# First relation layer emptied by ScalarE, bases combined by column halves, rounding rests on VectorE in a fixed order

### Which function is being tuned?

```python
for l in range(3):                                    # block L2
    h_self = h
    fwd_neigh = _mean_agg(h, src, dst, n) @ W_fwd[l].T
    bwd_neigh = _mean_agg(h, dst, src, n) @ W_bwd[l].T
    cat = jnp.concatenate((h_self, fwd_neigh, bwd_neigh), axis=1)
    h = jax.nn.relu(cat @ W_self[l].T)
...
def rgcn_gate_layer(x, row, col, edge_type, basis, att, gate_w, root, bias):   # block L3
    w = jnp.einsum('rb,bio->rio', att, basis)         # 2 relations, 30 bases of 512 x 512
    x_j = x[col]
    for r in range(NUM_RELATIONS):
        gate = jax.nn.sigmoid(x_j @ gate_w[r, :, 0])
        msgs.append(gate[:, None] * x_j @ w[r])
    msg = jnp.where((edge_type == 0)[:, None], msgs[0], msgs[1])
    return jax.ops.segment_sum(msg, row, num_segments=x.shape[0]) + x @ root + bias
h = jax.nn.relu(rgcn_gate_layer(x, row, col, edge_type, basis1, att1, gate_w1, root1, bias1))
out = rgcn_gate_layer(h, row, col, edge_type, basis2, att2, gate_w2, root2, bias2)
```

### What was edited?

The first relation layer's blocks O0 are emptied by ScalarE with the relu in the same pass, and the bias of that layer enters PSUM as a product of a row of ones with the bias row. The bases are combined by column halves: 30 halves of the first 1024 columns, then 30 of the second, for each relation layer; the first half of each run is a plain scaling in place of a cleared accumulator, and the loops are unrolled. All rests of the three layers and of the relation stage go from GpSimd to VectorE, each at a fixed place between the combination's instructions. The upper part of the second relation layer's weights is made by ScalarE after P10 in place of before it.

```diff
--- before.py
+++ after.py
@@ -133,7 +133,7 @@
     if _l < 2:
         LATER.append((f"hT{_l}", K4, "act"))
 for _l in range(2):
-    LATER += [(f"T{_l}", K4, "act"), (f"gate{_l}", NC, "act"), (f"P{_l}0", K4, "act"), (f"P{_l}1", K4, "act"), (f"O{_l}", NC, "dve")]
+    LATER += [(f"T{_l}", K4, "act"), (f"gate{_l}", NC, "act"), (f"P{_l}0", K4, "act"), (f"P{_l}1", K4, "act"), (f"O{_l}", NC, ("act", "dve")[_l])]
 
 
...
         s_out = sem("s_out")
@@ -617,18 +618,34 @@
             sp.dma_start(aux[:, 0:6400], adj_d).then_inc(s_adj_in, 16)
             sp.dma_start(raw, a["L2_gnn_W_init"].rearrange("(k p) n -> p k n", p=P)).then_inc(s_rawin, 16)
 
-            for l in range(2):
+
+            def load_bases(first, count):
+
+                l, c, b = first // (2 * NBASE), first // NBASE % 2, first % NBASE
                 halves = a[f"L3_gnn_basis{l + 1}"].rearrange("b (c k p) n -> b c p k n", c=2, p=P)
-                with sp.Fori(0, NBASE // 3) as i:
-                    for u in range(6):
-
-                        sp.wait_ge(s_bas_used[u % 3], i * 2 + (l * 2 * NBASE // 3 + u // 3 + 1))
-                        sp.dma_start(bas[u % 3].rearrange("p (o k n) -> p o k n", o=1, k=2),
-                                     halves[bass.ds(i * 3 + u // 2, 1), u % 2].rearrange("o p k n -> p o k n")).then_inc(s_bas_in[u % 3], 16)
-                if l == 0:
-
-                    sp.wait_ge(s_rel, 1)
-                    sp.dma_start(rel_d, acc).then_inc(s_rel_out, 16)
+                with sp.Fori(0, count // 3) as i:
+                    for u in range(3):
+                        sp.wait_ge(s_bas_used[u], i + (first // 3 + 1))
+                        sp.dma_start(bas[u].rearrange("p (o k n) -> p o k n", o=1, k=2),
+                                     halves[bass.ds(i * 3 + (b + u), 1), c].rearrange("o p k n -> p o k n")).then_inc(s_bas_in[u], 16)
+
+            def load_three(first):
+
+                l, c, b = first // (2 * NBASE), first // NBASE % 2, first % NBASE
+                halves = a[f"L3_gnn_basis{l + 1}"].rearrange("b (c k p) n -> b c p k n", c=2, p=P)
+                for u in range(3):
+                    sp.wait_ge(s_bas_used[u], first // 3 + 1)
+                    sp.dma_start(bas[u].rearrange("p (k n) -> p k n", k=2), halves[b + u, c]).then_inc(s_bas_in[u], 16)
+
+            load_three(0)
+            for run in range(4):
+                load_bases(NBASE * run + 3, NBASE - 3)
+                if run < 3:
+                    load_three(NBASE * (run + 1))
+                if run < 2:
+
+                    sp.wait_ge(s_rel, run + 1)
+                    sp.dma_start(rel_d[:, :, 1024 * run:1024 * (run + 1)], acc[:, :, 1024 * run:1024 * (run + 1)]).then_inc(s_rel_out, 16)
 
             sp.wait_ge(s_by_dve, plan.by.count("dve"))
             sp.dma_start(out[0:(NC - 1) * P].rearrange("(m p) n -> p m n", p=P), xs[:, 0:NC - 1, :]).then_inc(s_out, 16)
@@ -725,31 +742,10 @@
                 pool.indirect_dma_start(out=ringu[:, t % 12, :], out_offset=None, in_=u_d,
                                         in_offset=bass.IndirectOffsetOnAxis(ap=dstx[:, t:t + 1], axis=0)).then_inc(s_row_in[t % 12], 16)
 
-            def rest_of(name, all_of, rest, upper):
-                for k in range(K4):
-                    pool.wait_ge(s_by_act, plan.by[:plan.number(name, k)].count("act"))
-                    pool.tensor_tensor(rest[k], all_of[k], upper[:, k, :], ALU.subtract).then_inc(s_rest, 1)
-
-            for l in range(LAYERS):
-                rest_of(("hT", "hT0", "hT1")[l], t_all[0], t_rest[0], t_upper[0])
-                rest_of(f"F{l}", t_all[1], t_rest[1], t_upper[1])
-                for j in range(3):
-
-                    pool.wait_ge(s_w_upper, 3 * l + j + 1)
-                    pool.tensor_tensor(w_rest[j], w_all[j], w_upper[j], ALU.subtract).then_inc(s_rest, 1)
-                rest_of(f"B{l}", t_all[2], t_rest[2], t_upper[2])
-
             pool.wait_ge(s_norm, 6)
             pool.wait_ge(s_l3par, 8 * 16)
             pool.tensor_tensor(xs[:, :, :], xs[:, :, :], rows[:, 1, :].unsqueeze(1).to_broadcast([P, NC, D]), ALU.add).then_inc(s_xb, 1)
 
-            for l in range(2):
-
-                pool.wait_ge(s_w_upper, 3 * LAYERS + l + 1)
-                for r in range(2):
-                    pool.tensor_tensor(rel_r[l][:, r], rel_w[l][:, r], rel_upper[:, r], ALU.subtract).then_inc(s_rest, 1)
-                for r in range(2):
-                    rest_of(f"P{l}{r}", p_all[r], p_rest[r], t_upper[r + 1])
 
         @block.scalar
         def _(act):
@@ -960,7 +956,7 @@
             for l in range(2):
                 act.dma_start(root[l], a[f"L3_gnn_root{l + 1}"].rearrange("(k p) n -> p k n", p=P)).then_inc(s_root, 16)
             act.dma_start(aux[:, 0:6400], adj_d).then_inc(s_adj_in, 16)
-            act.wait_ge(s_rel_out, 16)
+            act.wait_ge(s_rel_out, 32)
             act.dma_start(rel_w[0], rel_d).then_inc(s_rel_in, 16)
             norm(5, hn, xs, ACT.Relu)
             for l in range(2):
@@ -973,13 +969,22 @@
                         last = act.activation(gx[:, r, m, :], hn[:, m, :], ACT.Copy, scale=gate[:, m, r:r + 1])
                     last.then_inc(s_gx, 1)
 
+                def upper_of_rel():
+                    if l == 0:
+                        act.wait_ge(s_rel_in, 16)
+                    else:
+                        act.wait_ge(s_rel, 4)
+                    act.activation(rel_upper, rel_w[l], ACT.Copy).then_inc(s_w_upper, 1)
+
                 if l == 0:
-                    act.wait_ge(s_rel_in, 16)
-                else:
-                    act.wait_ge(s_rel, 2)
-                act.activation(rel_upper, rel_w[l], ACT.Copy).then_inc(s_w_upper, 1)
-                for r in range(2):
-                    take_split(f"P{l}{r}", p_all[r], t_upper[r + 1])
+                    upper_of_rel()
+                take_split(f"P{l}0", p_all[0], t_upper[1])
+                if l == 1:
+                    upper_of_rel()
+                take_split(f"P{l}1", p_all[1], t_upper[2])
+                if l == 0:
+                    for m in range(NC):
+                        take("O0", m, hn[:, m, :], func=ACT.Relu)
 
         @block.vector
         def _(dve):
@@ -1380,36 +1385,62 @@
             dve.tensor_tensor(meanb, both, degd.unsqueeze(1).to_broadcast([P, NC, NP]), ALU.mult).then_inc(s_mean, 1)
 
 
-            def combine(l, first, turns):
-
-
-                if first == 0:
-                    step(dve.memset(acc, 0.0))
-                done = step.n - 6 * first
-                with dve.Fori(first, first + turns) as i:
-                    for u in range(6):
-                        part = slice(u % 2 * 1024, u % 2 * 1024 + 1024)
-                        dve.wait_ge(s_bas_in[u % 3], i * 32 + (16 * (l * 2 * NBASE // 3 + u // 3) + 16))
-                        for r in range(2):
+            def combine(first, count):
+
+                for n in range(first, first + count):
+                    l, c, b, u = n // (2 * NBASE), n // NBASE % 2, n % NBASE, n % 3
+                    part = slice(1024 * c, 1024 * c + 1024)
+                    if b == 0 and l == 1:
+                        dve.wait_ge(s_rel_out, 16 * (c + 1))
+                    dve.wait_ge(s_bas_in[u], 16 * (n // 3 + 1))
+                    for r in range(2):
+                        factor = attb[:, l, b + r * NBASE:b + r * NBASE + 1]
+                        if b == 0:
+                            ins = dve.tensor_scalar(acc[:, r, part], bas[u], factor, None, ALU.mult)
+                        else:
                             if r == 0:
-                                dve.wait_ge(s_dve, i * 6 + (done + u - 1))
+                                dve.wait_ge(s_base_done, n)
                             else:
-                                dve.wait_ge(s_bas_used[(u - 2) % 3], i * 2 + (l * 2 * NBASE // 3 + (u - 2) // 3 + 2))
-                            dve.scalar_tensor_tensor(acc[:, r, part], bas[u % 3], attb[:, l, bass.ds(i * 3 + (u // 2 + r * NBASE), 1)],
-                                                     acc[:, r, part], ALU.mult, ALU.add).then_inc((s_dve, s_bas_used[u % 3])[r], 1)
-                step.n += 6 * turns
-                dve.wait_ge(s_dve, step.n)
-                for j in range(1, 3):
-                    dve.wait_ge(s_bas_used[j], 2 * (first + turns) + l * 2 * NBASE // 3 + 1)
-                if first + turns == NBASE // 3:
-                    dve.nop().then_inc(s_rel, 1)
+                                dve.wait_ge(s_bas_used[(n - 1) % 3], (n - 1) // 3 + 2)
+                            ins = dve.scalar_tensor_tensor(acc[:, r, part], bas[u], factor, acc[:, r, part], ALU.mult, ALU.add)
+                        ins.then_inc((s_base_done, s_bas_used[u])[r], 1)
+                    if b == NBASE - 1:
+                        dve.wait_ge(s_base_done, n + 1)
+                        dve.wait_ge(s_bas_used[u], n // 3 + 2)
+                        dve.nop().then_inc(s_rel, 1)
+
```

(68 more changed lines are left out.)

### What did one profiled run look like?

The page is one execution under the profiler, slowest core; times in us unless marked ns, Lnnn a source line. Parts: engine busy times, 40 slices in busy tenths (PEclk is TensorE's granted clock), DMA queues, the critical chain, the costliest instruction groups (busy, mean ns, idle before and its releaser), DMA issues.

```text
span 1553.6 us, 16656 instructions
## 1 busy us (share of the span) xinstructions
PE 1254.8 (81%) x5648; PEld 834.3 (54%) x5649; DVE 947.6 (61%) x1382; ACT 340.1 (22%) x493; POOL 590.6 (38%) x430
## 2 busy tenths in 40 slices
PE   4699488689975999997687767899999969904995
PEld 4454345445542775446277764467675755603564
DVE  7551688736546343430699934898998769995000
ACT  2202112221113221015311133222304142000410
POOL 5777777437733000002177600372706316000310
PEclk8799789799998999996899998999999969956898
DMA  6327489668630111002011120537365564672000
GB/s 222 80 74 235 148 291 306 218 201 250 185 92 1 42 41 70 1 37 56 11 41 41 37 111 1 195 111 264 107 194 185 176 252 130 203 218 80 0 0 33
DMA packets 79100, 191.91 MB, mean 124 GB/s; under 512 B 13183, under 2 KB 16220, under 8 KB 75461
## 3 DMA queue, kind: packets, MB, share of 16 engines
q1 hardware_dynamic: 57188, 119.48, 23.5%
q0 software_dynamic: 18928, 52.64, 12.0%
q10 hardware_dynamic: 2928, 19.01, 3.1%
HBM read 168.98 MB, written 22.03 MB: 123 GB/s over the span
## 4 chain that ended last, share of the span: by engine, by line
PE 48%; DVE 15%; POOL 12%; issue 10%; DMA 5%; ACT 5%; DVEq 1%; SPq 1%; ACTq 0%; POOLq 0%
PE ps L1534 12%; PE ps L1843 7%; DVE aux L1398 6%; POOL etab_d L676 5%; PE ps L1714 5%; PE ps L1704 4%; PE ps L1503 3%; PE ps L1645 3%; PE ps L1880 2%; POOL work_r L739 2%; PE ps L1683 2%; POOL aux L708 2%; PE ps L1524 2%; PE ps L1871 1%; PE ps L1763 1%
## 5 line engine op out<-in xcount | busy, mean ns | idle before, releaser
L1398 DVE SCALAR_TENSOR_TENSOR aux<-att,attb,aux 128x1024 f32<-128x1024 f32 x160 | 252.3, 1635 | 12.6 <-DMA att<-in_L_gnn_basis 11.5
L1534 PE MATMUL ps<-wA,hn 128*128 128x512 f32 (+1 forms) x480 | 132.3, 438 | 5.9 <-issue 5.9
L1398 DVE SCALAR_TENSOR_TENSOR aux<-wA,attb,aux 128x1024 f32<-128x1024 f32 x80 | 130.5, 1671 | 6.7 <-DMA wA<-in_L_gnn_basis 6.6
L725 POOL DMA_INDIRECT fT<-u_d,dstx x84 | 101.1, 1204 | 79.6 <-DVE work L1349 40.7
L1289 DVE TENSOR_SCALAR work<-iota,srcf,flag 128x640 bf16<-128x640 f16 x168 | 63.1, 441 | 89.7 <-PE ps L1684 89.6
L676 POOL DMA_INDIRECT etab_d<-aux,edge x80 | 96.6, 1207 | 45.5 <-issue 44.1
L1534 PEld LDWEIGHTS ps<-wA,hn 128*128 128x128 f32 x480 | 73.4, 193 | 64.7 <-issue 64.7
L1534 PE MATMUL ps<-aux,wA 128*128 128x512 f32 (+1 forms) x320 | 92.4, 452 | 7.0 <-issue 3.5
L1645 PE MATMUL ps<-work,hT 128*128 128x512 f32 x168 | 91.9, 637 | 7.4 <-DVE work L1243 5.8
L1777 PE MATMUL ps<-work_r 128*128 128x256 f32 x280 | 70.5, 292 | 21.5 <-DVE wA_r L1356 21.5
L1871 PE MATMUL ps<-work,hT 128*128 128x512 f32 x80 | 38.3, 624 | 59.2 <-DVE hn L1424 59.2
(11 more groups left out here) (375 smaller groups left out, 2869.5 us busy)
## 6 DMA issues: line engine op xcount, KB each, us to landing
att<-in_L_gnn_basis SPq DMA_DIRECT2D x80, 512.0 KB, 4.0
wA<-in_L_gnn_basis SPq DMA_DIRECT2D x40, 512.0 KB, 4.1
work<-early_d ACTq DMA_DIRECT2D x9, 1024.0 KB, 10.0
wA<-in_L_gnn_W_self SPq DMA_DIRECT2D x6, 1024.0 KB, 11.1
early_d<-work SPq DMA_DIRECT2D x4, 1024.0 KB, 5.7
wA<-in_L_gnn_W SPq DMA_DIRECT2D x4, 1024.0 KB, 13.9
wA<-in_L_gnn_W SPq DMA_DIRECT2D x8, 512.0 KB, 3.6
adj_d<-work SPq DMA_DIRECT2D x2, 1600.0 KB, 5.5
```

The lines of the kernel that those rows point to most:

```text
L725: pool.indirect_dma_start(out=ringu[:, t % 12, :], out_offset=None, in_=u_d, in_offset=bass.IndirectOffsetOnAxis(ap=dstx[:, t:t + 1], axis ...
L1398: dve.scalar_tensor_tensor(acc[:, r, part], bas[u % 3], attb[:, l, bass.ds(i * 3 + (u // 2 + r * NBASE), 1)], acc[:, r, part], ALU.mult, A ...
L1534: last = pe.matmul(o[:, at:to], lhsT, rhs[:, at:to], start=n == 0, stop=n == len(pairs) - 1)
```

### How long did it take before?

| | us |
|---|---|
| time before, median of 3 runs | 1550.4 (1549.34 to 1552.15) |
| profiled execution | 1555.81 |
| its span | 1553.6 |
| busy PE / DVE / ACT / POOL over the span | 1254.8 / 947.6 / 340.1 / 590.6 |

### Did it help?

New time over old: 0.9598, so faster.

The kernel after takes 1492.11 us (median of 9 runs, 1485.59 to 1495.42), beside 1553.09 us for the kernel before on the same chips (10 runs, 1549.34 to 1560.37): a ratio of 0.9598, 95% interval 0.9575 to 0.962, 61.0 us less. The profiled execution took 1486.19 us, its span is 1484.4. The two traces lie 69.2 us apart, more than the medians; 4.5 of that lie ahead of the layers, which begin at 984.0 us in the trace before, at 979.6 after, and in between, in no order with the edits, in the traces of the experiments. A few us between two traces are therefore no effect of an edit by themselves.

What follows compares the result with a forecast made beforehand. VectorE's order held up TensorE in the last relation stage. Saving 59.2 + 5.2 and 2.5 us, less 4.3 us for bias products, gave 62.6 us: likeliest 1488 us, range 1474 to 1506.

Steps and rivals of the forecast that it cites:

- bias products: First relation layer's output blocks: five added TensorE products, each a quarter of 3.44 us, costing 4.3 us.
- The pause: Before the first relation layer's fifth output block: TensorE's 59.2 us wait for VectorE, which empties blocks after combining, goes.
- waits for GpSimd: In the three layers before the relation stage: TensorE's 5.2 us of waiting for GpSimd's rests is saved.
- slow restart: First root product after TensorE's standstill: it ran at 5.95 us instead of 3.44, so 2.5 us more saved.
- faster combination: VectorE's combining of basis halves: the fast rate seen without GpSimd, 1.15 us an instruction, was taken for all.
- VectorE's rate without GpSimd: VectorE's combination instructions: 1.15 us each without GpSimd at work, against 2.0 us with it.
- VectorE keeps up: Three layers: VectorE needs 78 us a layer against TensorE's 84; relation-stage combination ends about when second-layer adjacency products begin.
- The prediction's way to the other side: Three layers: at 2.0 us an instruction VectorE needs 124 us against 84, ending about 1610 us; chance of slower 0.04.
- The new short waits: Waits from VectorE's fixed order: expected to about cancel against the saved relu pass; no size of their own.
- saved pass of VectorE: VectorE's relu pass is saved, about cancelling the new short waits; no size of its own.

### Why was the prediction right?

**The cause.** TensorE stood still for 59.2 us in the relation stage, because VectorE emptied the first relation layer's output blocks only behind the last of the second layer's combination; after the change that wait is gone. It makes nearly all of the 61.0 us between 1553.1 and 1492.1. The smaller terms almost cancel: about 7 us won in the three layers, about 6 lost to bias products.

**The pause and its amount: right.** The prediction counted 59.2 us for the pause, 5.2 us of waits for GpSimd and 2.5 us for a slow restart, less 4.3 us for the bias. The sum was 62.6 us, the forecast 1488 us, and 61.0 us and 1492.1 came (the forecast had started from a median of 1550.4 us, where more runs gave 1553.1). After the change the restart is gone too: the fifth block's root products take 3.63 us where they took 5.95, at a granted clock of 1.00 over 1320 to 1368, where before the clock stood at 0.50, the lower of its two levels, over 1360 to 1400, while TensorE was idle.

**Why the pause went: only half told.** The prediction gave the pause to the hand-over to ScalarE and used the faster combination as a condition. The runs show two remedies for one pause. With the hand-over alone, on the loops and GpSimd rests of before, the kernel took 1497.7 us, 56.0 us less; the combination still ended at 1418 us into the span, 50 us later than after the whole change, and TensorE waited only 2.3 us for what hung on it. With everything but the hand-over, the kernel took 1506.3 us, 47.4 us less; the combination then ended so much earlier that the pause shrank from 59.2 to 19.0 us. That earlier end is not VectorE's speed alone: from the start of the layers the combination ended after 432 us before, 389 in the kernel after, and 410 with all rests put back on GpSimd, the column halves kept and 81 halves in place of 66 ahead of the third layer's residual. So about half of it came with the halves, the unrolled loops and the order, which the prediction did not name as a cause, while GpSimd worked as before. The two gains add up to 103.4 us, the whole change brings 61.0: they are not to be added, since both are taken from the same wait.

**VectorE's rate without GpSimd: right.** The prediction took 1.15 us for a combination instruction from a stretch without GpSimd. 1.21 us came in the layers and 1.17 us beside the first output blocks. That it is GpSimd and not the unrolled halves was tried: with the rests back on GpSimd and the halves kept, an instruction took 1.59 us by the mean, against 1.28 in the kernel after (this mean counts the overlap of two instructions, which the 1.21 leaves out). One rest of GpSimd on 640 columns lengthened a pair of these instructions from 2.47 to 3.75 us. The Trainium skill states in "SBUF — State Buffer", section "Who interferes with whom", that a VectorE instruction with two SBUF inputs contends with a GpSimd instruction that reads SBUF, and that the ports they share are an exclusive lock. The trace agrees: pair and rest one after the other would take 2.47 + 1.54 = 4.01 us, and the pair with a rest inside took 3.75.

**VectorE keeps up: right, and narrowly.** It was forecast 78 us a layer against 84 of TensorE's products; the second layer's 88 us held 79.65 us of VectorE. The combination was to end about when the second relation layer's adjacency products begin; it ended 9.4 us ahead of them. The prediction's way to the other side, 1610 us if the combination stays slow, was tried by giving GpSimd subtractions in the layers and the first relation layer that nobody waits for: 1564.8 us, 11 slower than before. The direction held. The size did not, in part because the prediction put 2.0 us on every instruction, while 53 of them took 79.54 us there, 1.50 each, under even more GpSimd work than before. The 2.0 us came from the 24 us with the two largest rests of the relation stage, in which GpSimd was busy for 17.75.

**The bias products: the term that was mis-sized.** 4.3 us were forecast: for each of five blocks a quarter of the time of its four root products, 0.86 us. A bias product takes 1.05 us, the root products behind it 3.63 in place of 3.43, and a block went from 8.88 to 10.14 us: 6.3 us for five.

**The new short waits: right.** They were to cancel against a saved pass of VectorE. There are 1.1 us inside the first output block and 1.7 us more ahead of the relation stage, where the fixed order puts 15 halves before the third layer's residual. VectorE's relu pass, for which TensorE waited 2.3 us, is gone; 0.7 us for ScalarE's last pass stand in its place. They cancel to about 1 us.

**What stays open.** The column halves, the unrolled loops and the new order were not run by themselves, so which of them ended the combination earlier is not known. With them, and with GpSimd's rests, the kernel took 1513.0 us, and without them 1497.7, both with the hand-over; but the first of these also put 81 halves instead of 66 before the third layer's residual, and its waits explain the difference.

### What carries over to other kernels?

When one engine's program order makes another wait, look for every way to shorten that one wait and price the pair together: each alone brought 47 to 56 us here, both together 61. Before work is moved off GpSimd, count what its absence does to VectorE: 65 rests moved over, and the combination that ran beside them fell from about 1.65 to 1.30 us an instruction by the mean. Its busy time went from 382.8 to 295.5 us, 87 less, against 72 us for the rests. A fixed order that fits by a few us holds only as long as nothing else slows its engine; needless work on GpSimd, more than its rests had been, turned the gain of 61 us into a loss of 11.

### What did the runs show of the hardware?

A product of one row of weights is no cheaper than one of 128: the bias product (1 partition, 512 columns, float32) took 1.05 us, while four root products on 128 partitions took 3.63 us, 0.91 each.

The stretching is mutual: a GpSimd rest on 640 columns took 1.54 us where it began just ahead of a VectorE instruction, which then took 2.61 us in place of 1.27; where it began inside one it took up to 3.10 us. The same rest takes VectorE 0.82 us. "GPSIMD Engine Reference", section "4.1 Engine selection", in the Trainium skill calls GpSimd about twice as slow for elementwise work on two inputs; 1.54 against 0.82 us agrees.
